# One shared chain of moments, root and offsets for four layer norms in a graph network's node stage

### What is the reference?

```python
attn_out = out + x @ Wskip.T + bskip
h = _layernorm(x + attn_out, ln1_g, ln1_b)                                   # norm 0
f = leaky_relu(h @ W1.T + b1, negative_slope=0.01) @ W2.T + b2
L0 = _layernorm(h + f, ln2_g, ln2_b)                                         # norm 1
x = _layernorm(x + L0)                                                       # norm 2, no gain or bias
h = relu((x - mu) / sqrt(var + LN_EPS) * gamma + beta)                       # norm 3, of the same x
xl = h @ W_l + b_l
xr = h @ W_r + b_r
```

### Which lines change?

All norms of a step share one chain. Each step takes the statistics of the blocks of norm 0 (lag 2), norm 2 (lag 5) and norm 1 (lag 4), aggregates them into one tile `b.mv`, adds epsilon on VectorE, takes one root over 16 columns on ScalarE, and makes one reciprocal and two offsets. Norm 3 has no statistics of its own: its input is norm 2's output, so its mean is zero and its variance is v/(v+eps). Its combined scale on `y3` is 1/sqrt(v(1+eps)+eps^2), which the fourth column group carries, and it is applied to `y3` itself. Norm 0 is normalised one step later than its sum, the depth of the pipeline falls from 8 to 7 steps, and the order within a step changes on every engine.

```diff
-N_MEMSETS, N_PREP, SOFT, N_FIX = 20, 25, 10, 27
+N_MEMSETS, N_PREP, SOFT, N_FIX = 21, 25, 10, 27
+NORM_LAG = (2, 4, 5, 5)
...
+        b.mv = sb("b_mv", [P, 3, LANES, 2])
+        b.wide = sb("b_wide", [P, 4, LANES])
+        b.sd = sb("b_sd", [P, 4, LANES])
+        b.rstd = [sb(f"b_rstd{k}", [P, 4, LANES]) for k in range(2)]
+        b.nbias = [sb(f"b_nbias{k}", [P, 4, LANES]) for k in range(2)]
...
 # GpSimd
-                g = back(s, 5)
+                g = back(s, 4)
                 if active(g):
                     k = parity(g)
-
-                    eng.wait_ge(b.ln[1].applied, total(g, LANES))
-                    if since(g, 2):
-                        eng.wait_ge(b.ln[2].applied, total(back(g, 2), LANES))
-                    eng.tensor_tensor(lanes(b.y3[k]), lanes(b.z2), rows[:, 1:2, :]..., ALU.mult).then_inc(b.y3_ready, 1)
                     eng.wait_ge(b.xb_in[k], slot(g, 16))
                     eng.tensor_tensor(lanes(b.xb[k]), lanes(b.xb[k]), rows[:, 2:3, :]..., ALU.add).then_inc(b.y3_ready, 1)
+                    eng.wait_ge(b.ln[1].applied, total(g, LANES))
+                    ...
+                    eng.tensor_tensor(lanes(b.y3[k]), lanes(b.z2), rows[:, 1:2, :]..., ALU.mult).then_inc(b.y3_ready, 1)
...
 # VectorE, b_step, new
+                g = back(s, NORM_LAG[0])
+                    statistics(eng, 0, b.y[parity(g)], g)
+                g = back(s, NORM_LAG[2])
+                    eng.wait_ge(b.y3_ready, total(g, 3))
+                    statistics(eng, 2, b.y3[parity(g)], g)
+                g = back(s, NORM_LAG[1])
+                    eng.wait_ge(b.turned2, total(g, 1))
+                    statistics(eng, 1, y2_bank[parity(g)], g)
...
+                for i in (0, 2, 1):
+                        aggregate(eng, i, g)
...
+                eng.tensor_scalar(b.wide[:, 0:3, :], b.mv[:, :, :, 1], EPS, None, ALU.add).then_inc(b.widened, 1)
+                eng.tensor_scalar(b.wide[:, 3, :], b.mv[:, 2, :, 1], 1.0 + EPS, EPS * EPS, ALU.mult, ALU.add).then_inc(b.widened, 1)
                 g = back(s, 1)
                     eng.tensor_tensor(b.y[k], bank[1][:, :], b.agg[k], ALU.add).then_inc(b.y_ready, 1)
...
+                eng.wait_ge(b.root, total(s, 1))
+                eng.reciprocal(b.rstd[k][:, :, :], b.sd[:, :, :]).then_inc(b.ready, 1)
+                eng.scalar_tensor_tensor(out=b.nbias[k][:, 0:3, :], in0=b.mv[:, :, :, 0], scalar=-1.0, in1=b.rstd[k][:, 0:3, :], ...
+                eng.scalar_tensor_tensor(out=b.nbias[k][:, 3, :], in0=b.mv[:, 2, :, 0], scalar=-1.0, in1=b.rstd[k][:, 3, :], ...
+                g = back(s, 3)
+                    for h in range(2):
+                        eng.scalar_tensor_tensor(out=b.f[h], in0=bank[3 - h][:, :], scalar=cols[:, h:h + 1], in1=b.small[h], ...
+                g = back(s, 6)
                     (the two projections' additions, xl and xr)
+                g = back(s, 3)
+                    eng.scalar_tensor_tensor(out=b.y2T, in0=bank[4][:, :], scalar=cols[:, 2:3], in1=b.hT[parity(g)], ...
...
 # ScalarE, b_step, order after: hT(3), h1T(6), small[0](3), root(s), small[1](3), then
+                    normalise(eng, 1, y2_bank[parity(g)], b.z2, s)
+                    normalise(eng, 0, b.y[parity(g)], b.z, s)
+                    normalise(eng, 3, b.y3[parity(g)], b.z4, s)
+                    normalise(eng, 2, b.y3[k], b.x1[k], s)
...
 # TensorE, b_step, order after: up(3), projections(6), down(3), turn 1(2), turn 2(3), turn 4(5), skip(0)
...
-A_LAGS, B_LAGS, C_LAGS, D_LAGS = 4, 8, 2, 5
+A_LAGS, B_LAGS, C_LAGS, D_LAGS = 4, 7, 2, 5
```

More of the change, by code:

```diff
@@ L318, in build, with norm_tiles @@
         c.stored = sem2("c_stored")
-        def stats_tiles(name):
+        def norm_tiles(name):
             q = Phase()
             q.stats = sb(name + "_stats", [P, LANES, 6])
[L323 to L328, removed]
+            q.moments, q.applied, q.go = (sem(f"{name}_{n}") for n in ("moments", "applied", "go"))
             return q
@@ L345, in build @@
         b.xl, b.xr = tile2(), tile2()
-        b.ln = [stats_tiles(f"b_ln{k}") for k in range(4)]
+        b.ln = [norm_tiles(f"b_ln{k}") for k in range(4)]
+        b.mv = sb("b_mv", [P, 3, LANES, 2])
[3 more added lines that the diff above has]
+        b.nbias = [sb(f"b_nbias{k}", [P, 4, LANES]) for k in range(2)]
+        b.widened = sem("b_widened")
+        b.root = sem("b_root")
+        b.ready = sem("b_ready")
         b.go = sem("b_go")
@@ L488, in b_step @@
                     eng.dma_start(b.xT[k], t["xT"][:, bass.ds(at(s, W), W)]).then_inc(b.node_in[k], 16)
-                g = back(s, 4)
+                g = back(s, 3)
                 if active(g):
@@ L499, in b_step @@
                     eng.dma_start(x1_d[bass.ds(at(g, W), W), :].rearrange("(p j) f -> p (j f)", p=P), b.x1[k]).then_inc(b.x1_out[k], 16)
-                g = back(s, 8)
+                g = back(s, 7)
                 if active(g):
@@ L597, in b_step @@
                         ).then_inc(b.agg_in[k], 16)
-                g = back(s, 5)
+                g = back(s, 4)
                 if active(g):
                     k = parity(g)
+                    eng.wait_ge(b.xb_in[k], slot(g, 16))
+                    eng.tensor_tensor(lanes(b.xb[k]), lanes(b.xb[k]), rows[:, 2:3, :].to_broadcast([P, LANES, P]), ALU.add).then_inc(b.y3_ready, 1)
                     eng.wait_ge(b.ln[1].applied, total(g, LANES))
@@ L604, in b_step @@
                         eng.wait_ge(b.ln[2].applied, total(back(g, 2), LANES))
+                        eng.wait_ge(b.ln[3].applied, total(back(g, 2), LANES))
                     eng.tensor_tensor(lanes(b.y3[k]), lanes(b.z2), rows[:, 1:2, :].to_broadcast([P, LANES, P]), ALU.mult).then_inc(b.y3_ready, 1)
-                    eng.wait_ge(b.xb_in[k], slot(g, 16))
-                    eng.tensor_tensor(lanes(b.xb[k]), lanes(b.xb[k]), rows[:, 2:3, :].to_broadcast([P, LANES, P]), ALU.add).then_inc(b.y3_ready, 1)
                     eng.wait_ge(b.y3_ready, part(g, 3, 2))
@@ L657, in _, with statistics @@
                     ).then_inc(d.g_in[s % 2], 16)
-        def statistics(eng, ln, src, g):
+        def statistics(eng, i, src, g):
+            ln = b.ln[i]
             if since(g, 1):
@@ L666, in statistics, with aggregate, normalise @@
                 eng.bn_stats(ln.stats[:, j, :], src[:, j * P:(j + 1) * P]).then_inc(ln.moments, 1)
-        def aggregate(eng, ln, g):
+        def aggregate(eng, i, g):
+            ln = b.ln[i]
             eng.wait_ge(ln.moments, part(g, 2 * LANES, LANES))
-            if since(g, 1):
-                eng.wait_ge(ln.root, total(back(g, 1), 1))
-                eng.wait_ge(ln.ready, total(back(g, 1), 2))
             eng.sem_inc(ln.go, 1)
             for j in range(LANES):
[L675 to L696, removed]
+                eng.bn_aggr(b.mv[:, i, j, :], ln.stats[:, j, :]).then_inc(ln.moments, 1)
+        def normalise(eng, i, src, dst, s):
+            k = parity(s)
+            eng.wait_ge(b.ready, total(s, 3))
             for j in range(LANES):
                 eng.activation(dst[:, j * P:(j + 1) * P], src[:, j * P:(j + 1) * P], ACT.Identity,
-                               bias=ln.nbias[:, j:j + 1], scale=ln.rstd[:, j:j + 1]).then_inc(ln.applied, 1)
+                               bias=b.nbias[k][:, i, j:j + 1], scale=b.rstd[k][:, i, j:j + 1]).then_inc(b.ln[i].applied, 1)
         @block.vector
@@ L709, in _ @@
             eng.memset(epsc[:, :], EPS).then_inc(memset_done, 1)
+            eng.memset(b.mv[:, :, :, :], 0.0).then_inc(memset_done, 1)
             for k in range(2):
@@ L932, in b_step @@
             def b_step(s):
-                g = back(s, 4)
+                g = back(s, NORM_LAG[0])
+                if active(g):
+                    eng.wait_ge(b.y_ready, total(g, 1))
+                    statistics(eng, 0, b.y[parity(g)], g)
+                g = back(s, NORM_LAG[2])
+                if active(g):
+                    eng.wait_ge(b.y3_ready, total(g, 3))
+                    statistics(eng, 2, b.y3[parity(g)], g)
+                g = back(s, NORM_LAG[1])
                 if active(g):
                     eng.wait_ge(b.turned2, total(g, 1))
-                    statistics(eng, b.ln[1], y2_bank[parity(g)], g)
+                    statistics(eng, 1, y2_bank[parity(g)], g)
+                if since(s, 1):
+                    eng.wait_ge(b.ready, total(back(s, 1), 3))
+                    eng.wait_ge(b.root, total(back(s, 1), 1))
+                for i in (0, 2, 1):
+                    g = back(s, NORM_LAG[i])
+                    if active(g):
+                        aggregate(eng, i, g)
+                for i in (0, 2, 1):
+                    g = back(s, NORM_LAG[i])
+                    if active(g):
+                        eng.wait_ge(b.ln[i].moments, total(g, 2 * LANES))
+                eng.tensor_scalar(b.wide[:, 0:3, :], b.mv[:, :, :, 1], EPS, None, ALU.add).then_inc(b.widened, 1)
```

(131 more changed lines are left out.)

### What did one profiled run look like?

One profiled execution on the slowest core, in us unless ns is written; L12 is line 12 of the kernel. 1 busy time (PEld: TensorE's weight loads), 2 busy tenths in 40 slices (PEclk: granted clock), 3 DMA queues, 4 the chain that ended last, 5 costly groups with the idle time before them and its releaser, 6 DMA issues. The chain is left out here.

```text
span 3731.9 us, 64323 instructions
## 1 busy us (share of the span) xinstructions
PE 2709.1 (73%) x11219; PEld 1936.7 (52%) x11219; DVE 2774.1 (74%) x12576; ACT 2129.8 (57%) x6820; POOL 2691.3 (72%) x2654
## 2 busy tenths in 40 slices
PE   5888888988858878888888566666666665455554
PEld 4677777777735555555555455555555554122221
DVE  5777777777769989999999456556655665688887
ACT  1333323322349999999999444444444444477777
POOL 5777777777747777777776477777777775777774
PEclk9999999999979999999999655555555555677677
DMA  3444444444435555555555333333333333566665
GB/s 92 136 135 135 136 135 139 132 142 135 136 98 177 182 181 177 183 182 179 178 178 184 111 100 101 102 102 103 103 102 102 103 100 92 155 191 199 196 200 167
DMA packets 265028, 529.87 MB, mean 142 GB/s; under 512 B 58173, under 2 KB 60673, under 8 KB 264721
## 3 DMA queue, kind: packets, MB, share of 16 engines
q1 hardware_dynamic: 189313, 370.96, 28.8%
q0 software_dynamic: 75408, 156.24, 16.3%
HBM read 293.08 MB, written 233.89 MB: 141 GB/s over the span
## 5 line engine op out<-in xcount | busy, mean ns | idle before, releaser
L625 POOL DMA_INDIRECT arena<-xl_d,srcs x392 | 412.9, 1053 | 146.4 <-issue 119.2
L1441 PE MATMUL bank<-ident,arena 128*128 128x128 f32 x1568 | 259.5, 291 | 330.3 <-DMA arena<-in_x,srcs 141.7
L654 POOL DMA_INDIRECT arena<-gat_d,a_lasti x392 | 395.9, 1010 | 134.3 <-issue 129.2
L698 ACT ACTIVATE arena<-arena,b_ln_nbias,b_ln_rstd 128x128 f32<-128x128 f32 x1176 | 474.3, 493 | 27.7 <-DVE b_ln_nbias L686 25.7
L561 POOL DMA_INDIRECT arena<-in_x,srcs x392 | 375.8, 959 | 143.0 <-issue 143.0
L566 POOL DMA_INDIRECT arena<-in_x,dsts x392 | 386.7, 986 | 119.5 <-issue 98.8
L594 POOL DMA_INDIRECT arena<-agg_d,a_lasti x392 | 373.9, 954 | 129.5 <-issue 97.3
L1566 PE MATMUL bank<-att,arena 128*128 128x4 f32 x784 | 224.4, 357 | 324.0 <-ACT arena L1355 324.0
L625 POOL DMA_INDIRECT arena<-xr_d,dsts x392 | 373.2, 952 | 119.5 <-issue 78.6
L1566 PEld LDWEIGHTS bank<-att,arena 128*128 128x128 f32 x784 | 209.7, 327 | 478.3 <-ACT arena L1355 478.3
L1441 PEld LDWEIGHTS bank<-ident,arena 128*128 128x128 f32 x1568 | 173.1, 144 | 413.4 <-issue 212.0
(11 more groups left out here) (227 smaller groups left out, 7488.0 us busy)
## 6 DMA issues: line engine op xcount, KB each, us to landing
state_d<-arena SPq DMA_DIRECT2D x98, 520.0 KB
gat_d<-arena SPq DMA_DIRECT2D x98, 272.0 KB, 2.3
agg_d<-arena SPq DMA_DIRECT2D x98, 256.0 KB
arena<-in_xT SPq DMA_DIRECT2D x98, 256.0 KB
arena<-in_x SPq DMA_DIRECT2D x98, 256.0 KB
x_d<-arena SPq DMA_DIRECT2D x98, 256.0 KB
xl_d<-arena SPq DMA_DIRECT2D x98, 256.0 KB
xr_d<-arena SPq DMA_DIRECT2D x98, 256.0 KB
```

What stands on the lines that cost most here:

```text
L625: eng.indirect_dma_start(buf[ring(s, GATHERED)][:, j * P:(j + 1) * P], None, tab[:, :], bass.IndirectOffsetOnAxis(ap=col[:, at_col + j:at_ ...
L654: eng.indirect_dma_start(d.g[s % 4][:, j * GROW:(j + 1) * GROW], None, gat_d[:, :], bass.IndirectOffsetOnAxis(ap=a.lasti[:, n:n + 1].bitca ...
L698: eng.activation(dst[:, j * P:(j + 1) * P], src[:, j * P:(j + 1) * P], ACT.Identity, bias=ln.nbias[:, j:j + 1], scale=ln.rstd[:, j:j + 1]) ...
L1441: mm = eng.transpose(dst[:, j * P:(j + 1) * P], src[:, j * P:(j + 1) * P], ident[:, :])
```

### How long did it take before?

| | |
|---|---|
| median of three runs | 3734.56 us (3731.53 to 3735.43) |
| profiled execution, its own time | 3733.65 us |
| its span in the profile | 3731.9 us |
| busy over the span | TensorE 73%, VectorE 74%, ScalarE 57%, GpSimd 72% |
| 1500 to 1700 us, inside the node stage, busy of 200 us | TensorE 162.38, VectorE 182.61, ScalarE 186.31, GpSimd 148.76 |
| granted TensorE clock in that stretch | 0.98 of full speed |

### Faster or slower?

Change in run time: +0.77%.

| | before | after |
|---|---|---|
| median | 3733.05 us (3731.29 to 3735.43, 4 runs) | 3763.95 us (3762.37 to 3767.23, 4 runs) |
| span of the profiled execution | 3731.9 us | 3763.4 us |
| sums `y`, first to last of 98 | 974.3 us | 1020.5 us |
| last `y` to the first instruction of the next stage on VectorE | 68.1 us | 49.7 us |
| busy of 200 us (1500 to 1700): TensorE, VectorE, ScalarE, GpSimd | 162, 183, 186, 149 | 158, 167, 167, 143 |

The ratio is 1.0077 (95% interval 1.0059 to 1.0096): the change made the kernel slower. The row of the 98 sums `y` is the length of the stage's body. It grew by 46.2 us, 0.48 us a step; the stretch behind the last sum became 18.4 us shorter. In the stretch from 1500 to 1700 us VectorE and ScalarE both are busy for less time, as meant, yet each step took longer, so the engines wait more.

What follows compares the result with a forecast made beforehand. ScalarE and VectorE bound the first node stage; a 9.5 us loop would remain of 10.0 us a step, about 45 us over 98 steps, plus a few from drain, less some coupling: 3690 us, range 3655 to 3722.

Steps and rivals of the forecast that it cites:

- The loop that is left: First node stage, one step: ScalarE scaling 0.78, TensorE products 1.98, second slope 0.62, sixteen normalisations 6.0; 9.5 us with handovers.
- The gain that it brings: First node stage: 10.0 less 9.5 us a step over 98 steps, about 45 us.
- my 10.0 us: Step time before the change, from 80 normalisations from PSUM, four a step: twenty steps in 200 us.
- the 1.4 us for norm 0: First part of the 1.4 + 1.5 + 3.2 us for ScalarE's sixteen normalisations, about 6.0 us with overlap.
- all handovers of that loop: Between the engines of the remaining loop: they raise the sum from 9.4 to 9.5 us a step.
- GpSimd's part: GpSimd's work stays; its three passes and TensorE's transposes come out just below the 9.5 us loop.
- the root itself: ScalarE's shared root, with the first slope, hides under TensorE's second half.
- The drain: End of the stage: one fewer lag of drain adds a few us to the gain.
- The way to slower: Shared chain: late GpSimd sum or transpose holds four norms, 0.8 us a step, near 3764 us; slower by over 0.2%: 0.12.

### Why was the prediction wrong?

The prediction was 3690 us (3655 to 3722) and faster by over 0.2% with a chance of 0.78. Measured were 3763.95 us, slower by 0.77%: a tensor operation of GpSimd held VectorE's small offsets, on which all norms now wait, in most steps.

**The loop that is left: right. The gain that it brings: only about half of it.** I argued that a loop of one scaling, two products, the second leaky slope and sixteen normalisations would be left, 9.5 us a step, against 10.0 us before. With GpSimd's addition to `xb` moved ahead of the gathers, and all else as in the change, most steps take 9.41 to 9.5 us, and that kernel took 3675.18 us, inside the range.

But my 10.0 us were a mean of unlike steps. Before, 58 of the last 89 steps take only 9.6 to 9.8 us. The programs of TensorE, VectorE and ScalarE run in rounds of eight steps, and two steps of a round are longer, about 10.3 us and 11.4 to 12.3 us; such longer steps stay after the change. Nine more steps take 11.8 us, some 19 us in sum above ordinary ones, and in each of these nine a tensor pass of GpSimd held an offset of the kernel before. (The hold itself is 1.0 to 1.1 us; no run parts it from the rest of such a step.)

With the addition moved ahead, the body took 41.8 us less than before (974.3 to 932.5). About 19 of these come from such held steps that are gone, which I had not seen, and only about 23, 0.23 us a step, are left for the shorter loop. So that kernel lies in my range partly by luck. There are two small slips in the sum as well: 0.5 us over 98 steps is 49 us and not 45, and the 1.4 us for norm 0 stand in none of my rows, where the trace shows 1.65 us in that step. Norms that run back to back overlap, and in the kernel with the addition ahead the sixteen together did take 6.0 us.

**The failed step: the sum gave all handovers of that loop 0.1 us, with no term for the offsets, and took GpSimd's part as unchanged because its work stays.** Between ScalarE's root and ScalarE's norms stand the reciprocal and the offsets on VectorE, and I reckoned only with the root itself, as hidden under TensorE's second half. The offsets of norms 0 to 2 measured 1.33 us in most steps instead of 0.17 us. That is the main cause of the measured outcome: GpSimd's addition to `xb`, which the change moved from behind the multiplication to right behind the gathers, holds the offsets until it ends, 78 times in 105 and 90.9 us in sum; ScalarE's first norm waits for them, 17.0 us in 200 us. Moving that addition ahead of the gathers brought the kernel to 3675.18 us; putting it back into its old place, between the multiplication and the sum, brought 3674.16 us; leaving it where the change put it and reading one operand of the offsets from PSUM brought 3671.53 us. Each removes the hold in another way and each is 89 to 92 us below the changed kernel. The steps show the same: the 98 sums take 88.0 us less with the addition ahead of the gathers (1020.5 less 932.5), near the 90.9 us.

The rule behind it, as these runs show it: the offsets on VectorE, with both inputs in SBUF, wait for the end of a tensor operation of GpSimd that reads SBUF; with one input in PSUM the two run side by side, 0.17 us beside 1.29 us. Whether GpSimd waits in the same way for VectorE, no run here shows. The Trainium skill has the rule in "SBUF — State Buffer", section "Who interferes with whom": a VectorE instruction with two SBUF inputs contends with a GpSimd instruction that reads SBUF, and the loser waits for the whole instruction. These traces agree for VectorE as the loser, with 1.33 us against 0.17.

**Why a chance meeting became a steady one.** This is read from the traces; no run tests it alone. After the offsets come 1.5 us of norm 1 on ScalarE; GpSimd then makes its two other passes and four gathers, and its addition begins some 9.2 us behind the end of the offsets. VectorE's next offsets come, unhindered, also some 9.2 us behind the last ones (9.38 us from start to start, less 0.17). Both sides hang on the end of the same offsets, so a delay moves both alike and the next step meets again. In the kernel after this holds for seven steps of most rounds of eight. Where a round of VectorE's loop begins, its step is longer (12.8 to 13.6 us from offsets to offsets), GpSimd's addition comes 2.3 to 2.8 us ahead of the offsets, they take 0.17 us once, and then it begins anew.

**The drain was undersized.** I put "a few" us on the shorter pipeline. The time from the last sum to the next stage fell by 18.4 us (68.1 to 49.7), and this is in the main why a body that is 46.2 us longer ends in a kernel only 31 us longer. Not all of it need be the shorter pipeline: three held offsets, 0.9 to 1.0 us each, lay in that stretch before and none after.

**The way to slower: its time came out by luck, its reason was wrong.** I named a late sum from GpSimd or a late transpose that holds back all four norms through the shared chain, 10.3 us a step and 3764 us. The step came to 10.52 us on the mean and the kernel to 3763.95 us. But the sum from GpSimd was not late: from 1500 to 1700 us the statistics waited 0.3 us for it, and putting GpSimd's addition back between the two other passes, which does delay the sum, made the kernel faster. What was right in it is that one late link now holds all sixteen normalisations; before, a held offset such as the one at 1596.86 us delayed two norms of four.

**What could have been read beforehand.** The spread of the old offsets, 143 ns at the least and 1236 ns at the most for four columns, with a median of 153, showed the hold, though not which operands it takes: its long instances end with a pass of GpSimd. A mean of 177 ns from 1500 to 1700 us hid them.

### What carries over to other kernels?

Before moving a GpSimd tensor operation, list the VectorE operations with two SBUF inputs and ask which of them can now meet it; if one stands on the chain, put the GpSimd operation where VectorE reads PSUM or one tensor only. Look at minimum, median and maximum of the small operations, not at the mean: where the maximum of one and the same instruction is eight times its median, as here, look for what ends together with the long ones. When many waits are folded into one chain, its smallest link deserves the care that the largest had, since here a hold of 1.16 us a step cost more than leaving out four statistics, three roots and nine small operations a step had saved.

### What did the runs show of the hardware that was not expected?

The hold begins before GpSimd's recorded start. In two steps of the kernel after, offsets began 0.55 and 0.56 us ahead of the record of the addition, with 0.17 us of work, and still ended behind it, after 1.88 and 1.87 us; one that began 0.67 us ahead ran freely. In both the last gather was still in its record (its end was 0.53 to 0.54 us off). In the kernel whose offsets read PSUM the same distance, 0.56 us, cost nothing. "Perfetto Trace Analysis" of the Trainium skill, section "GPSIMD Engine Instruction", starts the record at the first read of a tensor, behind a wait in the operation's queue. That the record is shorter than the operation would fit; no run here shows what goes on ahead of it.

Gathers do not hold such operations: in the kernel before, offsets with two SBUF inputs took 0.16 us at 1603.26 us, in the midst of a gather recorded from 1602.84 to 1603.78, and all 193 offsets there that lay wholly inside a recorded gather took 0.14 to 0.17 us. Only GpSimd's tensor passes held them. Operations of VectorE with a single input were not held either: in the kernel after, statistics of a tensor in SBUF have a median of 278 ns inside GpSimd's tensor passes (262 of them, 294 ns at most) and 277 ns apart from them.
